# First-layer attention: where a finished batch's output turn, copy and projection stand in the queues of TensorE and ScalarE

**Profiler page.** How to read it: one execution, slowest core, us unless ns; L and a number is a source line. 1 busy time by engine, 2 the same in 40 slices (tenths; PEclk the granted TensorE clock), 3 DMA queues, 4 the chain that set the end, 5 groups by cost and what they waited for, 6 DMA issues and landing times. The chain is left out here.

```text
span 2178.9 us, 34450 instructions
## 1 busy us (share of the span) xinstructions
PE 1473.2 (68%) x9560; PEld 880.6 (40%) x9561; DVE 1405.8 (65%) x2225; ACT 1036.3 (48%) x1460; POOL 602.2 (28%) x700
## 2 busy tenths in 40 slices
PE   0785888886993600588888888825554451999990
PEld 0673555552331400233333333202222351999990
DVE  6654555653336996699999999848887756222223
ACT  0352444452442733388888887826665210333330
POOL 6101444440000043255455455510002205000005
PEclk9997999997996755699999999955555555999995
DMA  6243332210000014455555555389994222111105
GB/s 225 65 123 109 89 87 85 85 56 0 0 0 0 0 58 147 124 177 184 185 175 184 178 184 178 154 306 316 316 319 173 90 89 80 36 36 36 37 30 159
DMA packets 239873, 265.72 MB, mean 122 GB/s; under 512 B 25138, under 2 KB 199923, under 8 KB 239827
## 3 DMA queue, kind: packets, MB, share of 16 engines
q1 hardware_dynamic: 230514, 238.55, 32.9%
q0 software_dynamic: 6480, 17.70, 2.6%
q10 hardware_dynamic: 2832, 8.95, 1.1%
HBM read 152.65 MB, written 111.80 MB: 121 GB/s over the span
## 5 line engine op out<-in xcount | busy, mean ns | idle before, releaser
L1407 POOL TENSOR_SCALAR stair<-group 128x1024 f16<-128x1024 int16 x256 | 267.5, 1045 | 265.0 <-ACT group L1426 256.9
L1573 PE MATMUL pA<-k_st,q_st 96*128 96x256 bf16 x488 | 96.6, 280 | 144.0 <-DVEq L1484 129.1
L1815 ACT ACTIVATE pb<-pi 128x1024 bf16<-128x1024 int16 x128 | 135.2, 1057 | 110.9 <-DVE pi L1789 107.6
L1789 DVE TENSOR_TENSOR pi<-ex,pr 128x1024 int16<-128x1024 f32 x128 | 154.9, 1219 | 46.9 <-DMA ex<-ex_dram 20.3
L1488 DVE TENSOR_REDUCE nmax<-pA 128x2 f32<-128x512 f32 x244 | 166.2, 681 | 21.9 <-PE pA L1573 21.9
L1592 PE MATMUL pT<-stair,eye 128*128 128x512 f16 x512 | 132.8, 382 | 57.8 <-DVE ex L1522 30.7
L1431 ACT ACTIVATE power<-pT,cols 128x1024 f32<-128x1024 f32 x128 | 142.0, 1109 | 55.9 <-PE pT L1592 54.6
L550 POOL TENSOR_SCALAR_AFFINE_SELECT prob<-prob 128x512 f32<-128x512 f32 x192 | 115.7, 634 | 187.3 <-ACT prob L710 187.3
L1514 DVE SCALAR_TENSOR_TENSOR pT<-fixed,pT 128x1024 f32<-128x1024 int32 x128 | 155.7, 1216 | 9.8 <-PE pT L1599 7.5
L1522 DVE SCALAR_TENSOR_TENSOR ex<-pT,power 128x1024 f32<-128x1024 f32 x128 | 154.9, 1210 | 0.3
L2293 PEld LDWEIGHTS ph<-xT,w_now 128*128 128x128 f32 x1248 | 148.3, 195 | 3.6 <-DVE w_now L2219 0.9
(11 more groups left out here) (324 smaller groups left out, 3066.1 us busy)
## 6 DMA issues: line engine op xcount, KB each, us to landing
ex_dram<-ex SPq DMA_DIRECT2D x128, 512.0 KB, 2.8
ex<-ex_dram SPq DMA_DIRECT2D x128, 512.0 KB, 4.8
qk_dram<-parts SPq DMA_DIRECT2D x32, 768.0 KB, 4.2
q_st<-qk_dram SPq DMA_DIRECT2D x384, 64.0 KB, 2.5
k_st<-qk_dram SPq DMA_DIRECT2D x384, 64.0 KB, 2.4
ew<-in_L_ffn_W ACTq DMA_DIRECT2D x8, 1024.0 KB, 18.7
ew<-in_L_ffn_W SPq DMA_DIRECT2D x8, 1024.0 KB, 8.8
sorted_x<-zero SPq DMA_DIRECT2D x39, 128.0 KB, 3.4
```

The source lines that it names most:

```text
L1407: ins = pool.tensor_scalar(stair[:, k, x, :], group[:, k, :], 250 / 3, off, ALU.mult, ALU.add)
L1573: ins = pe.matmul(slot[:, j * S:(j + 1) * S], q_st[par][0:ONES, h, j * P:(j + 1) * P], k_st[par][0:ONES, h, :], start=True, stop=True, ski ...
L1789: dve.tensor_tensor(pi[:, g % 2], ex[:, g % RING], pr[g % 2][:, :].unsqueeze(1).broadcast_to([P, 2, 512]), ALU.mult)\
L1815: act.activation(pb[:, g % 2], pi[:, g % 2], ACT.Copy).then_inc(cast, 1)
```

**Timings so far.**

| what | value |
|---|---|
| time, median of 3 runs | 2181.22 us (2180.43 to 2183.39) |
| profiled execution: its own time | 2180.53 us |
| profiled execution: span of the trace | 2178.9 us |
| TensorE, window 200 to 520 us | 259.45 us busy of 320 |
| VectorE, same window | 178.77 us busy |
| ScalarE, same window | 142.59 us busy |
| GpSimd, same window | 125.83 us busy |
| TensorE clock granted, same window | 0.96 |

**Computes.**

```python
xn = x * rsqrt(mean(x * x) + EPS) * g
q, k, v = split(xn @ Wqkv, 3)                  # per head and window of 128 tokens
k_ext = concatenate([shift_prev(k), k])        # the window before and the own one
scores = einsum('bhnqd,bhnkd->bhnqk', q, k_ext) / sqrt(dh)
p = softmax(where(mask, scores, finfo.min))
o = einsum('bhnqk,bhnkd->bhnqd', p, v_ext)
h = o.reshape(B, S, D) @ Wo                    # the "projection"
return x + h
```

**Change tried.** On TensorE, `turned` (the transposed scores of chunk g) is issued first in each chunk, and `out_turn` (chunk 2) and `out_project` (chunk 3) of the batch before follow it. On ScalarE the copy `out_copy` of chunk 2 follows the Exp of that chunk. Nothing is added or left out.

```diff
@@ TensorE, body
                 for g in range(GC):
                     i = b * GC + g
+                    turned(i, g, par, b)
                     if g == 2 and not first(b):
                         out_turn(b - 1, 1 - par)
                     if g == 3 and not first(b):
                         out_project(b - 1, i - 2)
-                    turned(i, g, par, b)
                     if not final(b):
                         if g % 2 == 0:
                             pe.wait_ge(ld[1 - par][g // 2], 12 * 16 * (n + (1 if par == 0 else 2)))
@@ ScalarE, body
                     if back(b, g, 2):
                         raw_copy(i - 2, g % 2)
+                    exponential(i, g)
                     if g == 2 and not first(b):
                         out_copy(b - 1)
-                    exponential(i, g)
                     if g == 0 and not first(b):
                         row_out(b * 2 + 1, 1, b)
```

**Estimate beforehand.** The prediction took TensorE to bound the first attention, though not alone, as it idles for VectorE's normalised output. From 2181.2 us, minus 3.5 us for 14 batches, plus 0.8 us for the last, it forecast 2178.5 us, range 2171 to 2181.5.

**Effect.** New time over old: 0.9975, so close to no change.

| | kernel before | changed kernel |
|---|---|---|
| median | 2183.36 us (8 runs, 2178.43 to 2186.41) | 2177.88 us (8 runs, 2174.48 to 2179.2) |
| ratio to before, 95% interval | 1 | 0.9975 (0.9964 to 0.9986) |
| profiled execution: its own time | 2180.53 us | 2178.26 us |
| profiled execution: span | 2178.9 us | 2176.6 us |
| period of a middle batch (3rd to 14th output copy, divided by 11) | 18.46 us | 18.05 us |

The account below looks back on a forecast made before the run.

Parts of the forecast that it names:

- the outcome given 0.6: Whole kernel: time within 0.2% of before, chance 0.6; faster by over 0.2% had 0.34, slower by over 0.2% had 0.06.
- most of the gain lost on a load of k_st: Chunk 2, middle batches: scores could start about 0.75 us earlier, but k_st lands near 343.4, leaving 0.1 us gain.
- 2171 us for loads that land early enough: Fast case, k_st loads ahead of chunk-2 scores: each batch gains 0.8 us, time near 2171 us.
- The projection would stay bound to a normalisation: Chunk 3, middle batch: projection still waits for VectorE's normalisation after the chunk-2 scores, staying near 347.4.
- Chunk 3 would gain 0.15 us: Chunk 3: scores end about 0.5 us earlier, but VectorE does residual and statistics first; gain 0.15 us.
- Per batch 0.25 us, over 14 batches 3.5 us: Middle batches: chunk-2 gain of 0.1 us and chunk-3 gain of 0.15 us, 3.5 us over 14 batches.
- The last batch would lose 0.8 us: Last batch: output copy behind an Exp, then the residual, hold up later work; end about 0.8 us later.
- 1.3 us for the values held up: Last batch: output copy ending behind an Exp holds up the values at 489.33 by about 1.3 us.
- The slow side: Every batch: copy behind the Exp holds up the turning back and values by 0.3 us, giving 2185 us.

**Why the prediction was right.**

Forecast was a gain of 2.7 us, 2178.5 us in all, most likely within 0.2% of before. Measured is 2177.88 us, a gain of about 5.5 us (ratio 0.9975, 0.9964 to 0.9986), inside the range, though it is slightly more than 0.2%, so the outcome given 0.6 missed by a little. The direction and the mechanism were right; the size per batch was too small, and so was the chance of 0.34 given to a gain of over 0.2%. That the absolute time came within 0.7 us is partly luck: the forecast counted down from 2181.2 us, and the kernel before measured 2183.36 us with more executions, which made up for most of the gain that the forecast missed.

The main cause, shown: **the projection no longer has the chunk-3 transposed scores between it and the chunk-3 scores, so these come 0.66 us sooner behind it; 0.28 us of that reaches VectorE's maxima and so the next batch.** With only the projection moved behind the transposed scores, and output turn and copy left where they were, the batch period fell from 18.46 to 18.16 us and the time ratio to the kernel before was 0.9976, the same as with the full change. With only the output turn and the copy moved, the period was 18.36 us and the ratio 0.9995.

- **The idle time ahead of the output turn would be filled, and most of the gain lost on a load of k_st.** Right. The turn's wait fell from 1.35 to 0.58 us, and TensorE now waits for k_st, the stack that the chunk-2 scores read, in every middle batch (6.9 us in 14 waits, 1.0 us in 2 before). The scores follow the first of these loads by 4.91 us, 4.98 before, so the gain there was 0.07 us, forecast 0.1. With four of the k_st loads sent out earlier the period fell from 18.05 to 17.50 us, and the time was 2169.41 us, where the forecast had 2171 us for loads that land early enough; the same edit on the old order changed nothing (18.46 us, ratio 0.9995). The Trainium skill, "DMA: Bandwidth & Descriptors", section "Rules for kernel authors", advises to issue the DMA early and wait on it late. The traces agree: at 2.3 us from issue to landing in the changed kernel (2.4 us before), these four loads sent out ahead of the rows of maxima instead of behind them were worth 0.56 us per batch.
- **The projection would stay bound to a normalisation that follows the chunk-2 scores.** Right: it starts 3.91 us behind them before, 3.92 us after. The transposed scores now fill the 0.78 us that TensorE had waited there.
- **Chunk 3 would gain 0.15 us, as residual and statistics stand ahead of the maxima.** This is the term that was mis-sized: it measured 0.28 us. The forecast named 0.19 us in which VectorE waited for scores ahead of the maxima, and put 0.15 us on this step. In the kernel before, the maxima start 0.20 us behind the printed end of the statistics (350.47 + 0.75 = 351.22 us, maxima at 351.42 us). In the changed kernel the maxima start at 349.75 us, while the statistics are printed until 349.83 us. With their scores ready, the maxima overlap the printed end of the statistics by 0.08 us; the gap of 0.20 us seen before was a wait for the scores. Both together make the 0.28 us. That VectorE's order limits the gain was right: with the statistics moved behind the maxima in the changed kernel the period fell to 17.71 us and the ratio to 0.9954.
- **Per batch 0.25 us, over 14 batches 3.5 us.** It was 0.40 us and 5.7 us. In one middle batch of the traces the load step makes 0.07 us of it and chunk 3 makes 0.28 us; this batch is 18.06 us long in place of 18.42 us, and the rest is the difference between one batch and the mean of eleven.
- **The last batch would lose 0.8 us, as the copy behind the Exp holds up the turning back, and the residual then does so again.** The mechanism is there. In the changed kernel's last batch these two turnings back wait for the copy and for the residual:

```profile
485.32 0.44 PE L622 MATMUL pw<-ident,raw 128*128 128x128 f32 x2 [1.59 <-ACT oT L704]
...
489.94 0.44 PE L622 MATMUL pw<-ident,raw 128*128 128x128 f32 x2 [0.84 <-DVE h L768]
```

  From the last maxima to the last output copy it took 19.32 us against 19.50 us before. Before, about 0.7 us of that stretch was transposes at half clock (0.69 and 1.11 us in place of 0.44 and 0.66), so at the same clock the loss is about 0.5 us. With only the projection moved the stretch took 18.07 us, so moving the output turn and the copy costs 1.25 us there; forecast was 1.3 us for the values held up. Moving the projection alone makes the last batch about 0.7 us shorter at the same clock (18.80 to 18.07 us), which the forecast didn't have. The 0.84 us wait for the residual belongs to that move: it is the same with the copy left in its old place. With 5.7 us gained in the middle batches and 0.5 us lost in the last one the sum is 5.2 us, against 5.5 us measured.
- **The slow side, a copy that holds up every batch by 0.3 us.** It did not come. In the middle batch the turning back starts 1.61 us behind the chunk-2 scores before and 1.62 us after. With the copy put back ahead of the Exp the period was 18.04 us in the one execution taken, the same.

**What to carry to other kernels.**

A gap in front of an instruction is worth only as much as what comes next can start earlier: before moving work into it, list for the instruction behind it every input (buffer, load, result of another engine) with the time at which each is ready, as the second latest becomes the new bound. Here filling the 1.35 us gap ahead of the output turn gave 0.1 us per batch, and filling the 0.78 us gap ahead of the projection gave 0.3 us. After such a change, read the waits again: the two that came up here, for a load and for VectorE's maxima, were each taken away by moving a few instructions in one queue, worth 0.56 and 0.34 us per batch, more than or nearly as much as the change itself.

**What the runs showed of the hardware.**

- **The clock at the end of a stage decides microseconds that look like a gain.** The last projection is the same eight matmuls in both kernels, and ahead of it stand two turns of the same size (L622, L630). Before, in the timeline of its last batch:

```profile
497.65 0.69 PE L622 MATMUL pw<-ident,raw 128*128 128x128 f32 x2 [0.51 <-ACT raw L700]
...
498.97 1.11 PE L630 MATMUL pw<-ident,on 128*128 128x128 f32 x4 [0.63 <-DVE on L761]
...
500.77 3.78 PE L639 MATMUL pw<-wo,oT 128*128 128x256 f32 x8 [0.69 <-ACT oT L704]
```

  After:

```profile
493.40 0.44 PE L622 MATMUL pw<-ident,raw 128*128 128x128 f32 x2 [0.50 <-ACT raw L700]
...
494.47 0.66 PE L630 MATMUL pw<-ident,on 128*128 128x128 f32 x4 [0.62 <-DVE on L761]
...
495.81 1.99 PE L639 MATMUL pw<-wo,oT 128*128 128x256 f32 x8 [0.69 <-ACT oT L704]
```

  The granted clock was 0.50 (1.2 GHz) from 498 us on before; after, it was 1.00 (2.4 GHz) until 500 us, when the projection was done. The two turns took 0.7 us and the projection 1.8 us longer before. That makes 2.5 of the 6.7 us by which the attention ended earlier in the profiled execution. Whether the change has a part in this is not shown. Before, TensorE's waits ahead of the drop were longer (one of 1.17 us for GpSimd's mask). But the kernel with only the projection moved had the same five waits ahead of its last projection as the changed kernel (0.84, 0.50, 0.50, 0.63 and 0.69 us, each within 0.01 us), and there this projection took 3.56 us:

```profile
499.05 3.56 PE L639 MATMUL pw<-wo,oT 128*128 128x256 f32 x8 [0.69 <-ACT oT L704]
```

  The Trainium skill, "TensorE: Matmul & The Clock Gate", Part 1, section "What's actually happening", says that the number of matmuls a kernel runs at the low clock before the clock rises varies from run to run. The traces point the same way: between 190 and 228 us, where every kernel runs TensorE's instructions in the same order, the mean granted clock lay between 0.72 and 0.86 in the eight traces, one of each kernel, and the first output turn started between 229.6 and 235.5 us. So this start, and with it the end of the attention, lies some microseconds apart between single executions, about as much as the change is worth. The period is free of it: the two kernels with the old order on TensorE and the old statistics have 18.46 us both, and the changed kernel has 18.05 us and, with only the copy put back, 18.04 us. The medians average over it.
- **Where one wait hides in several rows.** In the changed kernel the wait of the chunk-2 scores for k_st is printed as 0.43 us, but taking it away by issuing four loads earlier moved these scores 0.60 us closer to the turn. A further part stands in the row of the weight loads (PEld) of the same line, which the profile puts down to "issue" and not to the DMA. In the waits of the changed kernel, window 228 to 480 us:

```profile
PEld pS L572 <- issue: 10.1, 14, 1.7
```

  With the loads issued earlier this row and the one for k_st are both gone.
